# A fused attention and expert kernel: one weight loaded and split first, the weight fold moved behind the first scores, all job places set anew

## The chip, the cores and the metric

The kernel runs on the 8 cores of one Trainium2 chip. Each core does 2 of the 16 sequences, and no core waits for another. The metric is the device time in microseconds of the slowest core. Times are the median of several runs.

## The reference, cut to what matters

```python
def mha(xq, xk, xv, Wq, bq, Wk, bk, Wv, bv, Wo, bo, causal):      # 16 heads of 16
    q, k, v = xq @ Wq + bq, xk @ Wk + bk, xv @ Wv + bv            # per head
    scores = q @ k.T / sqrt(16)
    if causal: scores = where(tril, scores, min)
    return softmax(scores) @ v @ Wo + bo
h   = mha(layernorm(x), layernorm(x), layernorm(x), *layer1, causal=True)
x   = x + mha(h, ctx, ctx, *layer2, causal=False)
y   = layernorm(x)
w   = top-2 of (y @ W_gate + b_gate), kept as values at their experts   # 8 experts
out = x + sum_e w[e] * (relu(y @ W1[e] + b1[e]) @ W2[e] + b2[e])
```

x and ctx are 16 x 256 x 256 in float32, all weights are 256 x 256.

## The kernel before, in words

A core holds two sequences, and attention is done in four units: A0 and A1 (first layer, sequence 0 and 1), B0 and B1 (second layer). Each unit has 16 heads in two halves of 8. Products of activations and weights keep float32 accuracy by splitting each operand into a high part (rounded to the fast matmul type) and a low part (what is left), and by three matmuls: high x high, high x low, low x high. So each weight that comes from memory is split once: ACT copies the high part (`weight_high`, L523), and DVE (`weight_low`, L666) or POOL (L503) subtracts for the low part; POOL_SPLITS (L116) says which weights POOL does.

The queries and keys of a unit are not multiplied in three matmuls. They are stacked on the 128 partitions as four blocks of 16 elements a head: high, low, high for queries, high, high, low for keys, so that one matmul with 128 rows does the whole sum. The fourth block holds zeros or -1 and, later, the row maxima: the matmul for the shifted, transposed scores subtracts the maximum by itself. DMAs move the staged parts into the stacks: `fill_keys` (L351) issues six of them on SP's queue, four for the high and two for the low parts, `fill_queries` (L369) three on SP's queue. For unit A0 the three query copies go out on ACT's queue (`first_queries`, L554). The stacks' -1 rows are memsets on POOL (`set_minus`, L448), for which `fill_keys` waits.

The work on all engines is laid out by hand in ticks. In each tick PE does, in this order: the score of one head (S_START gives the first tick of each half unit), the shifted transposed score of one head (T_START), the products with the values (VALUES_AT), and the jobs of JOBS_AT, each a few matmuls into one of three banks: transposed rows (xt, ht), queries and keys of half the heads (q1, k1, q2, k2), values (v1, v2), maxima (mt), heads back to rows (hd, ot), output projection (wo), gate and experts (gate, gt, wt, bw, w1, w2). `fold` multiplies Wo1 of the first layer by Wq2 of the second into one weight, and `foldb` gives the bias that belongs to it. Behind the jobs come WARM_AFTER matmuls on zeros, and there are WARM_UP ahead of the first tick (`keep_warm`, L866). DVE takes the row maximum of each score (`row_max`, L693), ACT the exponent (`exponent`, L535), POOL sets the causal triangle to zero (L513). ACT and DVE empty the banks in the tick of the job, or one tick later if the job is in LATE (L132).

Weights are loaded in pairs (512 KB) by SP: `load_weights` (L330) at the start and at the ticks of LOADS_AT. SP works in order: a DMA with a wait holds up all DMAs behind it. In the kernel before, SP issues first, without a wait: the rows of sequence 0, the first pair (WQ1 and WK1), the identity, the biases, the rows of sequence 1, the second pair (WV1 and WK2), the causal mask, `rows` (three bias rows spread over the partitions) and the two weights of the fold. Then come the tick loop's: the stacks of A0, and behind them (CTX_LOAD, tick -2) the contexts, the third pair (WV2 and WO2) and `load_gate` (L347). The contexts, the first pairs and the fold's weights lie in `prob` until the first exponent writes there, so `exponent` of head 0 waits for `ctx_split` of both sequences and for foldb (L540). `split_gate` (L458) is POOL's split of the gate weights and of b2; it waits for their loads.

Each engine runs its own list of instructions in order and meets the others through semaphores. So a wait holds up all that stands behind it on the same engine.

## Time and profile before

| | |
|---|---|
| median of 3 runs | 164.32 us (164.27 to 166.46) |
| the profiled execution | 163.76 us |
| its span, slowest core (core 4) | 162.0 us (the 8 cores: 158.8 to 162.0) |
| PE, matmuls | 148.4 us busy (92%) x1220 |
| DVE | 104.9 us (65%) x324 |
| ACT | 93.6 us (58%) x186 |
| POOL | 73.2 us (45%) x89 |
| DMA | 15.10 MB, mean 93 GB/s |

Times of the trace count from the start of a core's span. Busy time of PE is modelled: two matmuls that follow one another overlap in the records, so in the timeline the spacing of starts tells more than the durations. In the chain of waits the pieces do not overlap. L12 is line 12 of the kernel before.

### The profile page before, as it was taken

The numbers are of one execution on the slowest core, as the hardware profiler recorded it, in microseconds if no ns is written. First come the engines' busy times: TensorE is split into PE (matmuls) and PEld (weight loads), VectorE is DVE, ScalarE is ACT, GpSimd is POOL, SyncE is SP. The second block draws the span as 40 slices with busy tenths as digits, with TensorE's granted clock in tenths as the row PEclk, the third lists the DMA queues.
The fourth block names the chain that finished last, engine by engine and source line by source line (L and its number), as shares of the span: only waits on it lengthen the run. The fifth ranks groups of instructions, "written<-read, shape, count | busy, mean of one in ns | idle before, by whom it ended". The sixth has DMA issues, their size and how long they took to land.

```text
span 162.0 us, 3395 instructions; the slowest of 8 cores (158.8 to 162.0 us)
## 1 busy us (share of the span) xinstructions
PE 148.4 (92%) x1220; PEld 128.7 (79%) x1220; DVE 104.9 (65%) x324; ACT 93.6 (58%) x186; POOL 73.2 (45%) x89
## 2 busy tenths in 40 slices
PE   6969869849979999999999999999999999999991
PEld 5759659838758788768868775889999999999990
DVE  5477549948899936998698756315766737542442
ACT  7444433555866978646697668694433544646330
POOL 8778823597896975606000001036333433633500
PEclk9999999995999999999999999999999999999999
DMA  3895979952243635751410000000000000200001
GB/s 100 194 270 161 282 169 298 308 198 49 89 151 116 196 130 192 259 155 52 164 36 0 2 6 2 0 0 4 0 0 4 2 0 0 69 0 0 0 4 65
DMA packets 15324, 15.10 MB, mean 93 GB/s; under 512 B 1771, under 2 KB 14411, under 8 KB 15307
## 3 DMA queue, kind: packets, MB, share of 16 engines
q1 hardware_dynamic: 14795, 14.03, 29.4%
q10 hardware_dynamic: 512, 0.85, 1.6%
q8 instruction: 10, 0.16, 0.5%
q14 instruction: 7, 0.06, 0.1%
HBM read 7.98 MB, written 0.52 MB: 52 GB/s over the span
## 4 chain that ended last, share of the span: by engine, by line
PE 69%; DMA 11%; DVE 7%; SPq 4%; ACT 3%; issue 2%; ACTq 0%; DVEq 0%
PE g_bank L878 22%; PE s_bank L878 11%; PE t_bank L1055 9%; PE s_bank L1042 8%; PE o_bank L1076 8%; DMA prob<-in_ctxT 4%; DMA prob<-in_watt 4%; PE g_bank L886 4%; DMA sums<-in_w 3%; SPq L365 3%; DVE mx L702 2%; PE g_bank L997 2%; SPq L389 1%; PE g_bank L1003 1%; DVE w_down L672 1%
## 5 line engine op out<-in xcount | busy, mean ns | idle before, releaser
L544 ACT ACTIVATE prob<-t_bank 128x384 f32<-128x384 f32 (+1 forms) x64 | 32.8, 543 | 11.0 <-PE t_bank L1055 9.4
L1042 PE MATMUL s_bank<-stack_k,stack_q 128*128 128x256 f32 x128 | 29.6, 317 | 5.1 <-DVE mx L709 3.1
L1042 PEld LDWEIGHTS s_bank<-stack_k,stack_q 128*128 128x128 f32 x128 | 20.2, 195 | 10.8 <-DVE mx L709 3.7
L1055 PE MATMUL t_bank<-stack_q,stack_k 128*128 128x256 f32 x128 | 26.6, 299 | 0.4 <-DMA stack_q<-mrow 0.3
L518 POOL TENSOR_TENSOR staging_q<-raw_own,staging_q 128x512 fp32r<-128x512 f32 x10 | 12.9, 1293 | 23.1 <-ACT staging_q L618 22.9
L702 DVE TENSOR_REDUCE mx<-s_bank 128x2 f32<-128x512 f32 x32 | 20.7, 685 | 2.7 <-PE s_bank L1042 2.5
L1055 PEld LDWEIGHTS t_bank<-stack_q,stack_k 128*128 128x128 f32 x128 | 20.0, 197 | 2.6 <-ACT prob L544 1.6
L878 PE MATMUL g_bank<-act_t,w_up 128*128 128x256 f32 x132 | 17.7, 285 | 0.0
L878 PEld LDWEIGHTS g_bank<-act_t,w_up 128*128 128x128 f32 x132 | 16.5, 191 | 0.7 <-issue 0.4
L513 POOL TENSOR_SCALAR_AFFINE_SELECT prob<-prob 128x256 f32<-128x256 f32 x32 | 13.7, 444 | 4.6 <-ACT prob L544 4.3
L1076 PE MATMUL o_bank<-prob,val 128*32 128x256 f32 (+1 forms) x256 | 15.4, 358 | 0.0
L709 DVE CUSTOM_DVE_ANT_0 s_bank<-s_bank,cst 128x256 f32<-128x256 f32 x32 | 14.8, 463 | 0.0
L442 POOL TENSOR_TENSOR rstd<-rstd,power 128x2 f32<-128x2 f32 x4 | 2.8, 699 | 25.9 <-DVE rstd L684 25.9
L793 DVE SCALAR_TENSOR_TENSOR sums<-g_bank,wexp,sums 128x256 f32<-128x256 f32 x20 | 8.7, 479 | 8.2 <-PE g_bank L878 8.0
L868 PE MATMUL o_bank<-staging_q 128*128 128x512 f32 x32 | 10.9, 479 | 1.4 <-POOL staging_q L446 1.4
L886 PE MATMUL g_bank<-act_t,w_att 128*128 128x256 f32 x72 | 10.1, 285 | 2.0 <-DVE act_t L731 2.0
L878 PE MATMUL g_bank<-w_down,staging_q 128*128 128x256 f32 x84 | 11.4, 285 | 0.0
L886 PEld LDWEIGHTS g_bank<-act_t,w_att 128*128 128x128 f32 x72 | 9.1, 190 | 2.8 <-DVE w_att L672 1.7
L518 POOL TENSOR_TENSOR o_t<-x_in,o_t 128x512 fp32r<-128x512 f32 x5 | 6.4, 1290 | 10.4 <-ACT o_t L618 10.4
L613 ACT ACTIVATE raw_own<-g_bank,bias 128x256 f32<-128x256 f32 x14 | 5.9, 471 | 8.5 <-PE g_bank L878 7.1
L706 DVE CUSTOM_DVE_ANT_0 s_bank<-s_bank,cst 128x128 f32<-128x128 f32 x32 | 9.6, 301 | 1.5 <-PE s_bank L1042 1.1
L878 PEld LDWEIGHTS g_bank<-w_down,staging_q 128*128 128x128 f32 x84 | 10.6, 192 | 0.0
(152 smaller groups left out, 285.4 us busy)
## 6 DMA issues: line engine op xcount, KB each, us to landing
stack_k<-w_down SPq DMA_DIRECT2D x24, 128.0 KB, 2.7
sums<-in_w SPq DMA_DIRECT2D x4, 512.0 KB, 4.5
raw_own<-in_w SPq DMA_DIRECT2D x4, 512.0 KB, 4.0
prob<-in_watt SPq DMA_DIRECT2D x3, 512.0 KB, 6.5
stack_q<-staging_q SPq DMA_DIRECT2D x12, 128.0 KB, 2.1
stack_q<-staging_q ACTq DMA_DIRECT2D x3, 256.0 KB, 4.4
stack_q<-staging_q SPq DMA_DIRECT2D x3, 256.0 KB, 3.4
x_in<-in_x SPq DMA_DIRECT2D x2, 256.0 KB, 4.3
```

What stands on the lines that cost most here:

```text
L513: nc.gpsimd.affine_select(out=diagonal, in_=diagonal, compare_op=ALU.is_ge, fill=0.0, base=0, pattern=[[0, 2], [1, P]], channel_multiplier ...
L518: nc.gpsimd.tensor_tensor(hid[number % HIDDEN][:, LO], relu[number % HIDDEN][:], hid[number % HIDDEN][:, HI], ALU.subtract).then_inc(hid_l ...
L544: nc.scalar.activation(prob[:, h % HALF, low:], t_bank[n % 2][:, low:], ACT.Exp, scale=HD ** -0.5) \
L702: nc.vector.tensor_reduce(mx[q][:, :, col:col + 1], s[:, :].rearrange("p (c k) -> p c k", c=2), AX.X, ALU.max).then_inc(max_done, 1)
L706: nc.vector.tensor_tensor_reduce(out=s[:, 0:P], in0=s[:, 0:P], in1=cst[:, CAUSAL + P:CAUSAL + 2 * P], scale=1.0, scalar=-3e38, op0=ALU.add ...
L709: nc.vector.tensor_tensor_reduce(out=s[:, S:2 * S], in0=s[:, S:2 * S], in1=cst[:, CAUSAL:CAUSAL + 2 * P], scale=1.0, scalar=-3e38, op0=ALU ...
L868: nc.tensor.matmul(o_bank[:], zeros[:, 0:P], zeros, start=True, stop=True)
L878: last = nc.tensor.matmul(g[:, o * D:(o + 1) * D], still[:, a, c, o * P:(o + 1) * P], moving[:, b, c, :], start=(c == 0 and a == b), stop= ...
L886: last = nc.tensor.matmul(g[:, 0:S], weights[:, a, c, o * P:(o + 1) * P], data[:, b, c, :], start=(c == 0 and a == b), stop=(c == C2 - 1 a ...
L1042: return nc.tensor.matmul(s_bank[g % 2][:, c * S:(c + 1) * S], stack_q[q][:, at(h), c * P:(c + 1) * P], stack_k[q][:, at(h), h % 2, :], st ...
L1055: return nc.tensor.matmul(t_bank[n % 2][:, col:col + S], stack_k[u % B][:, at(h), h % 2, c * P:(c + 1) * P], stack_q[u % B][:, at(h), :], ...
L1076: last = nc.tensor.matmul(o_bank[32 * i:32 * i + 32, lo:base + S], val[q][:, c, h, :], src, start=(c == 0), stop=(c == 1), skip_group_chec ...
```

## The change

The first pair is cut in two loads: WK1 first, then identity and biases, then WQ1 on a semaphore of its own; only WK1 is split ahead of the ticks, WQ1 at tick -19. `raw_place` puts the two where the pair had them. The loads of `rows`, of the fold's weights and of the first expert pair (pair 3) become entries of the tick loop (ticks -7, -3 and -1); contexts, third pair and gate go from tick -2 to -4. The fold goes from tick -3 to tick 7, its bias to tick 9. One key product of sequence 1 goes from tick -1 to tick 0. The second half of unit A0's scores starts at tick 8 instead of 9. `split_gate` goes from tick 10 to tick -5 of POOL. POOL_SPLITS gains weights 4, 14 and 16 and loses 15. Ahead of the ticks there are 14 warm-up matmuls instead of 20; of those in ticks there are 26 instead of 12. The other places shift by a few ticks.

```diff
--- before.py
+++ after.py
@@ -74,27 +74,27 @@
 
 
 
-S_START = (0, 9, 17, 25, 43, 53, 63, 71)
-T_START = (13, 22, 30, 41, 58, 66, 75, 84)
+S_START = (0, 8, 17, 25, 43, 53, 63, 71)
+T_START = (13, 22, 30, 41, 57, 66, 75, 84)
 BOTH_HALVES = (0, 1)
-WARM_UP = 20
-WARM_AFTER = {-19: 6, 3: 1, 4: 1, 5: 1, 6: 1, 7: 1, 8: 1}
+WARM_UP = 14
+WARM_AFTER = {-19: 8, -5: 2, -4: 1, -3: 1, -2: 2, -1: 1, 2: 2, 3: 2, 4: 1, 8: 2, 13: 1, 16: 1, 19: 2}
 S_AT = {start + i: 8 * m + i for m, start in enumerate(S_START) for i in range(HALF)}
 T_AT = {start + i: 8 * m + i for m, start in enumerate(T_START) for i in range(HALF)}
 
 
 
 JOBS_AT = {
-    -19: [("xt", 0)], -5: [("k1", 0)], -4: [("k1", 1)],
-    -3: [("q1", 0), ("q1", 1), ("xt", 1), ("foldb", 0), ("fold", 0)], -1: [("k1", 2), ("k1", 3)],
-    1: [("v1", 0)], 3: [("q1", 2)], 4: [("q1", 3)], 6: [("v1", 1)],
-    9: [("mt", 0)], 10: [("k2", 0)], 11: [("k2", 1)], 17: [("mt", 1)], 25: [("mt", 2)], 27: [("hd", 0)],
-    29: [("ot", 0)], 32: [("hd", 1)], 34: [("mt", 3), ("ot", 1), ("k2", 2)], 35: [("q2", 0)],
-    37: [("k2", 3), ("q2", 1)], 40: [("v2", 0)], 46: [("hd", 2)], 49: [("ot", 2)], 54: [("mt", 4), ("hd", 3)],
-    56: [("ot", 3)], 58: [("q2", 2)], 60: [("q2", 3)], 61: [("v2", 1), ("mt", 5)], 70: [("hd", 4)], 72: [("mt", 6)],
-    73: [("ot", 4)], 76: [("hd", 5)], 78: [("ot", 5)], 80: [("mt", 7), ("wo", 0)], 87: [("ht", 0), ("hd", 6)],
+    -19: [("xt", 0)], -6: [("k1", 0)], -5: [("k1", 1)], -4: [("q1", 0)], -3: [("q1", 1), ("xt", 1)], -1: [("k1", 2)],
+    0: [("k1", 3)], 1: [("v1", 0)], 3: [("q1", 2)], 4: [("q1", 3)], 6: [("v1", 1)], 7: [("fold", 0)], 8: [("mt", 0)],
+    9: [("foldb", 0)], 10: [("k2", 0)], 11: [("k2", 1)], 17: [("mt", 1)], 25: [("mt", 2)], 27: [("hd", 0)],
+    29: [("ot", 0)], 32: [("hd", 1)], 33: [("ot", 1), ("mt", 3)], 35: [("k2", 2), ("q2", 0)], 36: [("k2", 3)],
+    40: [("v2", 0)], 41: [("q2", 1)], 46: [("hd", 2)], 49: [("ot", 2)], 53: [("mt", 4)], 54: [("hd", 3)],
+    56: [("ot", 3)], 58: [("q2", 2)], 60: [("v2", 1)], 61: [("q2", 3), ("mt", 5)], 70: [("hd", 4)], 71: [("mt", 6)],
+    73: [("ot", 4)], 76: [("hd", 5)], 78: [("ot", 5)], 80: [("mt", 7)], 81: [("wo", 0)], 87: [("hd", 6), ("ht", 0)],
     90: [("w1", 0), ("ot", 6)], 91: [("gate", 0), ("w1", 1)],
-    92: [("w1", 2), ("gt", 0), ("w2", 0), ("w1", 3), ("w2", 1), ("w1", 4), ("hd", 7), ("w2", 2), ("ot", 7), ("w2", 3)],
+    92: [("w1", 2), ("gt", 0), ("w2", 0), ("w1", 3), ("w2", 1), ("w1", 4), ("hd", 7), ("w2", 2), ("ot", 7),
+         ("w2", 3)],
     93: [("w1", 5), ("wt", 0), ("wo", 1)], 95: [("bw", 0)], 96: [("w1", 6)],
     97: [("w2", 4), ("w2", 5), ("ht", 1), ("w1", 7), ("w2", 6), ("gate", 1), ("w1", 8), ("gt", 1), ("w2", 7),
          ("w1", 9), ("w1", 10), ("w2", 8), ("w1", 11), ("wt", 1), ("w2", 9)],
@@ -105,34 +105,35 @@
 JOBS = [(t, name, number) for t in sorted(JOBS_AT) for name, number in JOBS_AT[t]]
 
 VALUES_AT = {
-    21: [0], 24: [1], 29: [2], 30: [3], 35: [4], 42: [5], 48: [6], 52: [7], 62: [8], 68: [9], 73: [10], 74: [11],
-    83: [12], 85: [13], 88: [14], 92: [15],
+    21: [0], 23: [1], 29: [2], 30: [3], 38: [4], 42: [5], 48: [6], 51: [7], 62: [8], 68: [9], 73: [10], 74: [11],
+    82: [12], 85: [13], 89: [14], 92: [15],
 }
 
 
-WEIGHTS = [("att", n) for n in (WQ1, WK1, WV1, WK2, WV2, WO2)] + [(m, e) for e in range(E) for m in ("up", "down")]
+WEIGHTS = [("att", n) for n in (WK1, WQ1, WV1, WK2, WV2, WO2)] + [(m, e) for e in range(E) for m in ("up", "down")]
 ATT_PAIRS = 3
-EARLY_SPLITS = 2
-POOL_SPLITS = {3, 5, 6, 7, 8, 9, 10, 13, 15, 17, 18, 19}
+EARLY_SPLITS = 1
+POOL_SPLITS = {3, 4, 5, 6, 7, 8, 9, 10, 13, 14, 16, 17, 18, 19}
 LOWS_LATER = 1
 SPLITS_AT = {
-    -3: [2], 2: [3], 8: [4, 5], 9: [6], 12: [7], 15: [8], 18: [9], 20: [10], 21: [11], 27: [12], 29: [13], 32: [14],
-    34: [15], 38: [16, 17], 54: [18], 56: [19], 59: [20], 67: [21],
+    -19: [1], -3: [2], -1: [3], 4: [4, 5, 6, 7], 13: [8], 18: [9], 20: [10], 21: [11], 27: [12], 29: [13], 30: [14],
+    31: [15], 36: [16], 38: [17], 57: [18], 58: [19], 59: [20], 67: [21],
 }
-LOADS_AT = {5: [3], 12: [4], 17: [5], 21: [6], 25: [7], 35: [8], 38: [9], 54: [10]}
-
-LN1_STATS, LN1_NORM = -5, -3
-CTX_SPLIT = (3, 7)
-CTX_LOAD, GATE_SPLIT, B2_REST = -2, 10, 13
-FOLDED_BIAS = 15
-KEYS_FILL = (35, 56)
-RESIDUAL = (25, 30)
-LN2_VAR, LN2_NORM = (84, 96), (85, 97)
+LOADS_AT = {-1: [3], 5: [4], 9: [5], 26: [6], 28: [7], 35: [8], 38: [9], 55: [10]}
+
+LN1_STATS, LN1_NORM = -9, -4
+CTX_SPLIT = (1, 5)
+ROWS_LOAD, FOLD_LOAD = -7, -3
+CTX_LOAD, GATE_SPLIT, B2_REST = -4, -5, 6
+FOLDED_BIAS = 9
+KEYS_FILL = (33, 54)
+RESIDUAL = (25, 31)
+LN2_VAR, LN2_NORM = (86, 94), (86, 95)
 
 LATE = {
-    ("bw", 0), ("bw", 1), ("hd", 1), ("hd", 4), ("k1", 0), ("k1", 1), ("k1", 3), ("k2", 0), ("k2", 1), ("k2", 2),
-    ("ot", 2), ("ot", 6), ("ot", 7), ("q1", 2), ("q1", 3), ("q2", 1), ("q2", 3), ("v1", 0), ("v2", 0), ("v2", 1),
-    ("w2", 9), ("w2", 13), ("wo", 0), ("wo", 1),
+    ("bw", 0), ("bw", 1), ("fold", 0), ("foldb", 0), ("hd", 4), ("hd", 6), ("k1", 0), ("k1", 1), ("k1", 3), ("k2", 0),
+    ("k2", 1), ("k2", 3), ("ot", 2), ("ot", 6), ("ot", 7), ("q1", 0), ("q1", 2), ("q2", 0), ("v1", 0), ("v1", 1),
+    ("v2", 1), ("w2", 9), ("w2", 13),
 }
 FREE_TICK = max(S_AT) + 1
 TICKS = range(min(JOBS_AT), max(JOBS_AT) + 2)
@@ -255,6 +256,7 @@
         const_in, rows_in, ctx_loaded, fold_in, gate_in, b2_in = (
             sem(n) for n in ("const_in", "rows_in", "ctx_loaded", "fold_in", "gate_in", "b2_in"))
         x_loaded = [sem(f"x_loaded{q}") for q in range(B)]
+        queries_in = sem("queries_in")
         w_in = [sem(f"w_in{j}") for j in range(len(WEIGHTS) // 2)]
 
         filled_q = [sem(f"filled_q{f}") for f in range(2)]
@@ -302,7 +304,8 @@
             return raw_early[j] if j < RAW_EARLY else raw[j % RAW_PLACES]
 
         def raw_place(n):
-            return raw_pair(n // 2)[:, n % 2]
+            kind, i = WEIGHTS[n]
+            return raw_pair(n // 2)[:, i % 2 if kind == "att" else n % 2]
 
         def natural(w):
 
@@ -398,16 +401,15 @@
                 sp.dma_start(out[q].rearrange("(t p) d -> p t d", p=P), acc[q]).then_inc(out_stored, DMA_INC)
 
             load_x(0)
-            load_weights(0)
+            sp.dma_start(raw_pair(0)[:, WK1], watt[WK1].rearrange("(c p) n -> p c n", p=P)).then_inc(w_in[0], DMA_INC)
             sp.dma_start(cst[:, 0:P], const[:, 0:P]).then_inc(ident_in, DMA_INC)
             sp.dma_start(bias[:], bcol).then_inc(bias_in, DMA_INC)
+            sp.dma_start(raw_pair(0)[:, WQ1], watt[WQ1].rearrange("(c p) n -> p c n", p=P)).then_inc(queries_in, DMA_INC)
             sp.dma_start(q_bias[:, 0, :], bcol[:, BQ1:BQ1 + 2].rearrange("(w g) c -> g w c", w=PAIRS)) \
                 .then_inc(q_bias_in, DMA_INC)
             load_x(1)
+            sp.dma_start(cst[:, P:NCONST], const[:, P:NCONST]).then_inc(const_in, DMA_INC)
             load_weights(1)
-            sp.dma_start(cst[:, P:NCONST], const[:, P:NCONST]).then_inc(const_in, DMA_INC)
-            sp.dma_start(rows[:], brow.partition_broadcast(P)).then_inc(rows_in, DMA_INC)
-            load_fold()
             for tick in TICKS:
                 for _, name, number in jobs_at(tick - 1):
                     if name == "k1" and number % 2:
@@ -424,6 +426,10 @@
                             .then_inc(q_bias_in, DMA_INC)
                 if B2_REST == tick:
                     b2_rest()
+                if ROWS_LOAD == tick:
+                    sp.dma_start(rows[:], brow.partition_broadcast(P)).then_inc(rows_in, DMA_INC)
+                if FOLD_LOAD == tick:
+                    load_fold()
                 if CTX_LOAD == tick:
                     load_ctx()
                     load_weights(2)
@@ -521,7 +527,10 @@
         @block.scalar
         def _(act):
             def weight_high(n):
-                act.wait_ge(w_in[n // 2], DMA_INC)
+                if WEIGHTS[n] == ("att", WQ1):
+                    act.wait_ge(queries_in, DMA_INC)
+                else:
+                    act.wait_ge(w_in[n // 2], DMA_INC)
                 for later, name, count in ((WK2, "k1", 2 * B), (WV2, "v1", B), (WO2, "q1", 2 * B)):
                     if WEIGHTS[n] == ("att", later):
                         act.wait_ge(done[name], count)
```

## Rows read from the trace of the kernel before

**Rows 1.** The page: busy tenths of PE and its granted clock, 40 slices of 4.05 us.

```profile
PE   6969869849979999999999999999999999999991
...
PEclk9999999995999999999999999999999999999999
```

**Rows 2.** The chain that ended last, core 4: start us, us, what.

```profile
1.31 6.54 DMA prob<-in_watt
7.87 1.16 ACT w_att L531
...
11.55 1.69 PE g_bank L886 x12
...
13.82 0.62 SPq L365
...
17.27 1.37 SPq L365
18.68 7.28 DMA prob<-in_ctxT
...
29.61 4.67 DMA sums<-in_w
...
61.23 1.44 PE g_bank L878 x12
```

**Rows 3.** PE in order of time, core 4: start, us, line, out<-in, [idle before].

```profile
8.26 0.60 PE L893 MATMUL g_bank<-cst,res 128*128 128x128 f32 x4
...
15.27 1.01 PE L955 MATMUL g_bank<-bias,prob 128*128 128x1 f32 x8
16.14 1.97 PE L948 MATMUL g_bank<-prob 128*128 128x256 f32 x8
...
21.75 0.75 PE L1042 MATMUL s_bank<-stack_k,stack_q 128*128 128x256 f32 x4 [1.25 <-DMA stack_k<-w_down]
...
36.51 0.51 PE L1042 MATMUL s_bank<-stack_k,stack_q 128*128 128x256 f32 x2 [1.98 <-DVE mx L709]
36.85 0.60 PE L1055 MATMUL t_bank<-stack_q,stack_k 128*128 128x256 f32 x2
```

**Rows 4.** Span and mean granted clock of each core.

```profile
core 3: 160.3 us, clock 1.000
core 4: 162.0 us, clock 0.989
```

**Rows 5.** PE in order of time on core 3: second and third shifted score.

```profile
35.87 0.40 PE L1055 MATMUL t_bank<-stack_q,stack_k 128*128 128x256 f32 x2
...
36.85 0.41 PE L1055 MATMUL t_bank<-stack_q,stack_k 128*128 128x256 f32 x2
```

**Rows 6.** POOL in order of time, core 4: last memset, gate split, subtractions.

```profile
9.45 1.80 POOL L451 MEMSET stack_k<- 64x2048 f32 x1
...
31.30 1.74 POOL L506 TENSOR_TENSOR w_att<-raw_own,w_att 128x512 fp32r<-128x512 f32 x1
...
33.33 0.20 POOL L462 CAST wg_flat<-wg_raw 128x16 fp32r<-128x16 f32 x1
...
35.00 1.27 POOL L506 TENSOR_TENSOR w_up<-sums,w_up 128x512 fp32r<-128x512 f32 x1
```

**Rows 7.** DVE in order of time, core 4: statistics, normalising, a subtraction.

```profile
11.29 0.77 DVE L677 BATCH_NORM_STATS2 stats<-x_in 128x6 f32<-128x256 f32 x2
...
13.45 0.88 DVE L689 SCALAR_TENSOR_TENSOR res<-x_in,mv,rstd 128x256 f32<-128x256 f32 x2
...
31.19 0.70 DVE L672 TENSOR_TENSOR w_att<-raw_own,w_att 128x512 fp32r<-128x512 f32 x1
```

**Rows 8.** ACT's queue, core 4: the three query copies of unit A0.

```profile
15.25 2.09 ACTq L563 DMA_DIRECT2D stack_q<-staging_q  x3
```

**Rows 9.** SP's queue in order of time, core 4: the third pair.

```profile
19.80 0.55 SPq L335 DMA_DIRECT2D raw_own<-in_watt  x1
```

**Rows 10.** DMA issues, core 4: KB each, us from issue to landing (third pair).

```profile
raw_own<-in_watt SPq DMA_DIRECT2D x1, 512.0 KB, 8.2
```

## The prediction

> **What bounds the kernel now.** I read the slices of the page first: PE is at 9 tenths from the twelfth slice on, but at 4 to 9 in the first eleven, and the granted clock shows one slice at 5 [rows 1]. So what is left to win lies in the first 45 us. The chain of waits says what fills them on core 4, the slowest: the load of the first weight pair from 1.31 to 7.85 us; its split on ACT and DVE; the first key products at 11.55; six key copies that SP issues from 13.82 to 18.64; the context load that SP can issue only behind them (18.68, landed at 25.96); and the load of the first expert pair, issued at 29.61 and landed at 34.28 [rows 2]. PE in order of time shows what that means: the first score starts at 21.75, and ahead of 36.51 PE sat idle 1.98 us on a row maximum, because DVE waited for ACT and ACT for that last load [rows 3]. The second shifted score (T1; T0 and T2 are the ones beside it) starts at 36.85.
>
> T1 is a good mark for the rest. Core 4 ends at 162.0, 125.15 after it; core 3 ends at 160.3, and its T1 is at 35.87, so 124.43 [rows 3 to 5]. Core 3 kept a mean clock of 1.000, core 4 0.989 [rows 4]: I put the 0.7 us between them down to the half clock that followed the idle time. After T1 the cores do the same work at nearly the same pace, so I forecast T1 and add 124.4, or 125.15 if the clock falls.
>
> **To the first key copy.** The pair (512 KB) landed at 7.85 [rows 2]. The key weights alone are half of it and go first: they land between 4.6 (half of the 6.54 us) and 7.85; I take 6. Splitting them alone takes one copy of 1.16 from ACT, and as long a subtraction from DVE, out of the way of the transposed rows [rows 2]. The transposes started at 8.26 [rows 3], with the identity constant queued behind the pair; it now stands behind half of it and the warm-up products are 14 instead of 20, so they start between 6.5 and 8.26; I take 7. Transposes, copy and subtraction at some 0.6 each, as the row of the transposes: key products at 8.9, two of them 1.69 [rows 2], done at 10.6, and with a bias copy of some 0.5 (the first key copy of before went out 0.58 after them) 11.1. But fill_keys also waits for POOL's memset of the -1 rows, which ended at 11.25 and has the same work ahead of it [rows 6]. So the first key copy goes out at 11.3 instead of 13.82. With the late ends it is 12.4.
>
> **To the first score.** Four copies of the high part take 2.5 us at the spacing of the rows (13.82 to 18.64 for six, with slow last ones) [rows 2], to 13.8. The low part waits for DVE, which now has more ahead of it: the query weights' subtraction (query weights land about where the pair did, some 8.4; ACT copy 1.16, DVE as long: done at 10.7), then the statistics of the second sequence's rows and POOL's power, 2.16 (11.29 to 13.45) with the first key remainder beside the power, and 0.88 of normalising [rows 7], then the second key remainder of some 0.5: 14.3. The last two copies are issued by 15.6, 3.0 earlier than before. Queries: their two remainders end on DVE at 15.3, the third copy on ACT's queue goes out by 16.0; before, the three went out from 15.25 to 17.34 [rows 8]: 1.3 earlier. Before, the score came 3.1 after SP's last issue and 4.4 after ACT's. That gives 18.7 and 20.4 now; between them I take 19.7. Lower bound 18.3: SP issues all six without a wait, 0.65 each from 11.3, and 3.1 after that. Upper bound 20.8: the first copy goes out at 12.4, its late end. Gain 2.05 us.
>
> **From there to T1: PE.** This is where the change gives back. Before, the fold (1.97) and its bias (1.01) ran at 15.27 to 18.11 [rows 3], where PE had nothing else. Now both are behind the first score, and so is one more key product, 0.72 (half of 12 in 1.44 [rows 2]). PE's list from the first score to T1 is, at 0.12 per product of 256 columns: 15 score pairs 3.6, T0 0.24, key 0.72, two value products 2.88, two queries 1.44, fold and bias 2.98, the maxima's transposes 0.3, two second-layer keys 1.44, eight warm-up products of 512 columns 1.9. Sum 15.5. Before it was 11.3 (no key, no fold, six warm-ups), in a stretch of 15.1 (36.85 - 21.75). So 3.8 us of slack, two of them the idle time on the load, get used up: PE becomes the bound, T1 = 19.7 + 15.5 = 35.2, against 36.85. The expert load is now issued from about tick -1 and no longer behind the queries of unit 1, so that stall goes, and with PE always fed I expect no half clock.
>
> **What is late next: POOL.** split_gate moves from tick 10 to tick -5 and waits there for the gate load, which comes behind contexts and the third pair. POOL works in order, so everything behind it waits too: the low parts of weights 3, 4, 5, 6, 7 and of both contexts, and the first exponent waits for the second of these. The third pair landed at 28.0 (19.8 + 8.2, [rows 9, 10]), 6.25 after the first score, of which some 1.3 was SP issuing late; I take 5.0, so 24.7. Then the gate split, 1.67 (33.33 to 35.00), and seven subtractions of 1.27 [rows 6], 8.9: 35.3 with 0.1 of waits. The exponent's 0.5 on top lets T2 go at 35.8; after T1 at 35.2 it would go at 36.2 anyway, at core 3's spacing of 0.98 [rows 5]. Covered, by 0.4 us. If the cover goes, every later microsecond of the gate load is one of span.
>
> The price of a POOL subtraction is 1.27 alone and 1.74 in the row that starts beside a DVE subtraction of 0.70 at 31.19 [rows 6, 7]; seven at 1.74 would be 12.2. I take 1.27: the slower row needs a DVE subtraction beside it, and with weight 4's low part moved to POOL none stands beside these seven.
> The Trainium skill (SBUF — State Buffer, "SBUF: two separate sides") says that VectorE and GpSimd share one pair of ports as an exclusive lock, which a VectorE instruction takes against GpSimd's reads only with two SBUF inputs or in a two-port mode. By that rule row maxima and remainders, which read PSUM, cost POOL nothing, and the sum stays at 8.9; by the slower row it would be 12.2 and POOL would set T2 at 39.1. The two rows agree with the rule as far as they go.
>
> **Other edits.** Rows, fold and first expert pair behind the contexts: 2.1 MB, of which the last lands some 8 us after the first score; the fold product comes up on PE at 8.1 and so is just fed; ACT's copies of weights 6 and 7 wait for the pair and delay the fold's copy to about 10.7, where PE has just ended the fold. Nothing, with 2 us against it if the loads are slower. Weights 14 and 16 to POOL and 15 to DVE, in a stretch where PE is the bound [rows 1]: 0, within 0.5 either way. Three late warm-ups (ticks 16 and 19): 0 to 0.7; I take 0.3. The other job places shift by one to four ticks: 0, within 1 either way, as each window of PE there is nearly full.
>
> **Sum.** 35.2 + 124.4 + 0.3 = 159.9 us of span, for 162.0. The profiled execution took 163.76, 1.76 over its span: 161.7. The median of the runs shown, 164.32, is 0.56 above that execution: 162.2.
>
> **The rivals.** *POOL becomes the bound, and the kernel gets slower.* One mechanism: the gate load lands no earlier than before, at 28.0, since fold and expert pair share the rings with it. Then 28.0 + 1.7 + 8.9 = 38.6 for the first exponent and T2 at 39.1, for 37.8 before (36.85 and 0.98); PE sits idle before it, so the clock falls as before: +1.3, 165.6 us. With the subtractions at 1.74 it is +4.6, 168.9. It decides from a gate landing of about 26.7 on. For it: a wait early in an in-order engine, and a load behind 1 MB. Against: contexts are issued 3 us earlier. Chance 0.18 (0.05 of it beyond 2%).
> *The whole head start is kept.* The first score comes at its lower bound, 18.3, PE keeps to its list with no bubble, T1 at 33.8, late warm-ups and moved jobs cost nothing or give 0.3: 33.8 + 124.1 = 157.9, so 160.2 us. For it: the early PE rows are idle time that can only go. Against: DVE's longer list ahead of the low parts. Chance 0.22.
> *The stacks do not come earlier.* The rows load stands ahead of the stacks' copies as before (its tick, -7, has no wait of SP ahead of it), and so does the second pair; the rings, not the issues, set the landing, and the low parts are ready earlier but land at 21.5. Then T1 is at 37.0, the clock stays: 37.0 + 124.7 = 161.7, 164.0 us. Against: the six issues and three issues took the time from 13.82 to 18.64, not the rings alone. Chance 0.15.
>
> **How the numbers follow.** My forecast, 162.2 us, has 0.45; its own range is 161.0 to 163.6. About 2% is what a measurement of this kernel can tell from no change; faster by more than that is below 161.0, slower above 167.6. Faster: the second rival: 0.22. Slower: the far end of the first, 0.05. Within 2%: 0.73. The range reaches down to just below the second rival, 159.8, and up to the near end of the first, 165.6.
>
> **What would show it.** Right: first key copy at 11.3 and first score near 19.7 on the slowest core; T1 15 to 16 us later with PE nearly always busy; the second context's low part on POOL done at about 35; no slice at half clock. Wrong: PE waiting on the first exponent (POOL), ACT's first expert copy waiting for its load, the fold product waiting for fold_raw, or the time after T1 not 124 to 125 us: then the moved jobs did something that I priced at zero.

## The result, and the profile after

The changed kernel took 165.73 us (median of 12, 164.97 to 167.04) beside 164.60 for the kernel before on the same chip: a ratio of 1.0081 [1.0058, 1.0104]. It is a little slower, not 1.3% faster as forecast; 162.2 us was 3.5 too low, and the top of the range (165.6) just under the result. The ratios of this document leave out executions in which the cores of one die ran longer at a lower clock, while its times are medians over all executions, so those of e5 (one such of six) and e12 (two of six, its ratio rough) lie higher than their ratios. The profiled execution took 165.48, its span on the slowest core, 7, is 163.7. The page's slices (PE's busy tenths and granted clock, 4.09 us each):

```profile
PE   6995599987979899999999999999999999999991
...
PEclk9999559999999999999999999999999999999999
```

I had forecast that the half clock would go. It moved instead, from the tenth slice [rows 1] to the fifth and sixth, 16.4 to 24.6, and all eight cores have it (mean clock 0.968 to 0.979; before, 0.984 to 1.000). Busy time by stretch on core 7 (us, then PE's busy time with its count, PEld, DVE, ACT and POOL, then PE's clock, DMA share and GB/s):

```profile
12.00:16.00 4.00, 2.62 (x17) 1.82 (x15) 2.30 (x6) 1.01 (x3) 3.91 (x3) 1.00 0.60 162
16.00:20.00 4.00, 2.04 (x7) 1.57 (x7) 1.29 (x2) 1.24 (x3) 3.20 (x4) 0.63 0.97 261
20.00:24.00 4.00, 3.84 (x18) 3.88 (x19) 2.37 (x10) 1.29 (x3) 0.00 (x0) 0.52 1.00 254
```

PE was busy 2.62 and 2.04 of 4.00 us; the clock fell in the second of these stretches, and in the third, where the scores start, it is near 0.5, the level of 1.2 GHz. The fold and its bias had stood in that stretch [rows 3]. PE in order of time, core 7:

```profile
17.41 1.62 PE L895 MATMUL g_bank<-act_t,w_att 128*128 128x256 f32 x6 [1.97 <-DVE act_t L740]
...
20.16 0.77 PE L1051 MATMUL s_bank<-stack_k,stack_q 128*128 128x256 f32 x2 [0.70 <-DMA stack_q<-staging_q]
...
22.43 2.22 PE L887 MATMUL g_bank<-w_att,act_t 128*128 128x256 f32 x12
...
30.01 1.97 PE L957 MATMUL g_bank<-prob 128*128 128x256 f32 x8
...
38.09 0.50 PE L1064 MATMUL t_bank<-stack_q,stack_k 128*128 128x256 f32 x2 [0.71 <-DMA stack_q<-mrow]
...
38.90 0.40 PE L1064 MATMUL t_bank<-stack_q,stack_k 128*128 128x256 f32 x2
```

The first score came at 20.16 (forecast 19.7, before 21.75 [rows 3]), the second shifted score, T1, at 38.90 (forecast 35.2). What stands ahead of it the chain of waits shows (start, us, what):

```profile
11.70 0.62 SPq L368
...
21.35 10.53 DMA sums<-in_w
...
32.44 0.62 ACT w_down L542
33.05 0.52 ACT act_t L671
33.57 0.48 ACT w_att L597
34.05 0.27 ACT mrow L607
34.34 3.70 DMA stack_q<-mrow
```

The first key copy went out at 11.70, near the forecast 11.3 (13.82 before [rows 2]). Then the first expert pair took 10.5 us to land; on this core ACT's copies of weights 6 and 7 (L542, from `sums`) waited 0.80 for it, and behind them, in ACT's order, stand the fold's copy (L597) and the maxima's row (L607), whose 8 KB took 3.70 us to land. On the other seven cores the pair was there in time. There the four copies of weights 4 to 7, which the change puts together at tick 4, began only when PE's second value product of the first layer (L887) was done, 1.73 to 1.74 after ACT had come to them. ACT in order of time, core 7 and core 0:

```profile
31.90 0.63 ACT L542 ACTIVATE w_up<-sums 128x512 fp32r<-128x512 f32 x1 [0.80 <-DMA sums<-in_w]
```

```profile
31.43 1.15 ACT L542 ACTIVATE w_att<-raw_own 128x512 fp32r<-128x512 f32 x2 [1.74 <-PE g_bank L887]
32.48 0.61 ACT L542 ACTIVATE w_up<-sums 128x512 fp32r<-128x512 f32 x1
33.01 0.61 ACT L542 ACTIVATE w_down<-sums 128x512 fp32r<-128x512 f32 x1
...
34.52 0.36 ACT L607 ACTIVATE mrow<-g_bank 8x256 fp32r<-8x256 f32 x1
```

POOL in order of time on core 7:

```profile
27.89 0.20 POOL L468 CAST wg_flat<-wg_raw 128x16 fp32r<-128x16 f32 x1 [8.63 <-DMA wg_raw<-in_wg]
...
29.49 1.27 POOL L512 TENSOR_TENSOR w_att<-prob,w_att 128x512 fp32r<-128x512 f32 x1
...
36.92 1.26 POOL L505 TENSOR_TENSOR act_t<-prob,act_t 128x512 fp32r<-128x512 f32 x1
```

The gate landed here at 27.9, as late as in my first rival, and the second context's low part ended at 38.18. But the first shifted score ended only at 38.59, so POOL was covered by 0.4 us all the same: both came 3 to 4 us later than forecast.

### The profile page after: what moved, and what is told of

It is laid out like the page before. It is cut to its first block, busy times and chain, and to the rows that moved or that the text cites. A ratio compares the mean times of both kernels' runs of the same rounds, so it can differ in the third digit from the quotient of the medians.

```text
span 163.7 us, 3412 instructions; the slowest of 8 cores (161.9 to 163.7 us)
## 1 busy us (share of the span) xinstructions
PE 151.1 (92%) x1228; PEld 131.4 (80%) x1228; DVE 104.2 (64%) x322; ACT 93.6 (57%) x186; POOL 75.0 (46%) x91
## 4 chain that ended last, share of the span: by engine, by line
PE 73%; DMA 9%; DVE 6%; SPq 6%; ACT 3%; issue 2%; POOL 0%; DVEq 0%; ACTq 0%; POOLq 0%
PE g_bank L887 22%; PE s_bank L887 11%; PE t_bank L1064 8%; PE o_bank L1085 8%; PE s_bank L1051 8%; DMA sums<-in_w 6%; PE o_bank L877 5%; PE g_bank L895 4%; SPq L368 2%; DVE mx L711 2%; DMA stack_q<-mrow 2%; PE g_bank L1006 2%; PE g_bank L1012 1%; DVE w_down L681 1%; SPq L338 1%
## 5 line engine op out<-in xcount | busy, mean ns | idle before, releaser
L553 ACT ACTIVATE prob<-t_bank 128x384 f32<-128x384 f32 (+1 forms) x64 | 33.0, 543 | 11.9 <-PE t_bank L1064 10.4
L1064 PEld LDWEIGHTS t_bank<-stack_q,stack_k 128*128 128x128 f32 x128 | 19.3, 189 | 3.8 <-ACT prob L553 2.1
L887 PE MATMUL g_bank<-act_t,w_up 128*128 128x256 f32 x132 | 17.7, 285 | 0.0
L887 PEld LDWEIGHTS g_bank<-act_t,w_up 128*128 128x128 f32 x132 | 16.5, 191 | 0.7 <-issue 0.4
L877 PE MATMUL o_bank<-staging_q 128*128 128x512 f32 x40 | 14.4, 482 | 1.4 <-POOL staging_q L452 1.4
L519 POOL TENSOR_SCALAR_AFFINE_SELECT prob<-prob 128x256 f32<-128x256 f32 x32 | 13.2, 429 | 5.5 <-ACT prob L553 5.3
L718 DVE CUSTOM_DVE_ANT_0 s_bank<-s_bank,cst 128x256 f32<-128x256 f32 x32 | 14.9, 465 | 0.0
L895 PE MATMUL g_bank<-act_t,w_att 128*128 128x256 f32 x72 | 11.9, 308 | 2.5 <-DVE act_t L740 2.0
L895 PEld LDWEIGHTS g_bank<-act_t,w_att 128*128 128x128 f32 x72 | 10.5, 212 | 3.6 <-issue 2.6
L887 PE MATMUL g_bank<-w_down,staging_q 128*128 128x256 f32 x84 | 11.4, 285 | 0.0
L524 POOL TENSOR_TENSOR o_t<-x_in,o_t 128x512 fp32r<-128x512 f32 x5 | 6.5, 1290 | 10.4 <-ACT o_t L627 10.4
L877 PEld LDWEIGHTS o_bank<-staging_q 128*128 128x128 f32 x40 | 8.9, 239 | 2.9 <-POOL staging_q L452 1.4
```

The source lines that it names most:

```text
L519: nc.gpsimd.affine_select(out=diagonal, in_=diagonal, compare_op=ALU.is_ge, fill=0.0, base=0, pattern=[[0, 2], [1, P]], channel_multiplier ...
L524: nc.gpsimd.tensor_tensor(hid[number % HIDDEN][:, LO], relu[number % HIDDEN][:], hid[number % HIDDEN][:, HI], ALU.subtract).then_inc(hid_l ...
L553: nc.scalar.activation(prob[:, h % HALF, low:], t_bank[n % 2][:, low:], ACT.Exp, scale=HD ** -0.5) \
L718: nc.vector.tensor_tensor_reduce(out=s[:, S:2 * S], in0=s[:, S:2 * S], in1=cst[:, CAUSAL:CAUSAL + 2 * P], scale=1.0, scalar=-3e38, op0=ALU ...
L877: nc.tensor.matmul(o_bank[:], zeros[:, 0:P], zeros, start=True, stop=True)
L887: last = nc.tensor.matmul(g[:, o * D:(o + 1) * D], still[:, a, c, o * P:(o + 1) * P], moving[:, b, c, :], start=(c == 0 and a == b), stop= ...
```

## The experiments

Each was timed beside the kernel before on the same chip (its medians there: 164.19 to 164.75). Positions are read from PE in order of time on all eight cores of the profiled execution: the first score (S0) and the fold behind it as medians over the cores, T1 as earliest, median and slowest, and the rest of the span behind T1 as median.

| run | median us | ratio to before | S0 | S0 to fold | fold to T1 | T1 | rest |
|---|---|---|---|---|---|---|---|
| before | 164.60 | | 20.95 | ahead of S0 | | 33.81, 35.26, 36.85 | 124.7 |
| after | 165.73 | 1.0081 [1.0058, 1.0104] | 20.16 | 10.50 | 7.91 | 37.37, 38.50, 39.25 | 124.6 |
| e1 | 166.17 | 1.0088 [1.0061, 1.0116] | 20.23 | 10.02 | 7.68 | 36.97, 38.04, 38.65 | 124.6 |
| e2 | 165.39 | 1.0039 [1.0006, 1.0072] | 20.14 | 10.37 | 7.28 | 36.85, 37.89, 38.46 | 124.8 |
| e3 | 164.84 | 1.0007 [0.9976, 1.0039] | 20.34 | 8.46 | 8.30 | 36.27, 37.53, 38.64 | 124.9 |
| e4 | 164.06 | 0.9948 [0.9917, 0.9980] | 20.00 | 8.59 | 7.36 | 35.30, 36.12, 37.12 | 124.9 |
| e5 | 167.08 | 1.0134 [1.0068, 1.0200] | 23.60 | ahead of S0 | | 34.59, 37.87, 39.70 | 126.1 |
| e6 | 164.34 | 0.9995 [0.9962, 1.0027] | 21.39 | ahead of S0 | | 34.53, 35.81, 37.12 | 125.3 |
| e7 | 166.46 | 1.0109 [1.0054, 1.0165] | 20.28 | 8.29 | 7.39 | 35.80, 36.05, 36.44 | 127.2 |
| e8 | 164.09 | 0.9969 [0.9937, 1.0000] | 20.06 | 8.39 | 7.46 | 35.21, 36.16, 38.00 | 125.2 |
| e9 | 163.95 | 0.9964 [0.9922, 1.0005] | 20.27 | 8.30 | 7.28 | 35.40, 36.04, 36.97 | 125.3 |
| e10 | 164.80 | 0.9995 [0.9969, 1.0021] | 20.23 | 8.37 | 7.51 | 34.95, 36.53, 37.24 | 124.9 |
| e11 | 169.42 | 1.0341 [1.0299, 1.0383] | 20.12 | 10.29 | 7.37 | 37.16, 37.77, 38.13 | 128.5 |
| e12 | 168.49 | 1.0186 [1.0120, 1.0252] | 20.04 | 8.15 | 7.28 | 35.35, 35.95, 36.63 | 127.1 |
| e13 | 165.70 | 1.0083 [1.0056, 1.0110] | 20.09 | 9.88 | 7.37 | 36.60, 37.58, 38.16 | 125.0 |
| e14 | 164.22 | 0.9999 [0.9968, 1.0030] | 19.94 | 8.65 | 7.36 | 35.62, 35.89, 37.38 | 124.9 |

**e1, POOL's early wait.** The gate split and the rest of b2 at their old ticks:

```diff
-CTX_LOAD, GATE_SPLIT, B2_REST = -4, -5, 6
+CTX_LOAD, GATE_SPLIT, B2_REST = -4, 10, 13
```

> split_gate back to tick 10 (and the b2 copy to 13), nothing else undone. Theory A (ACT: the copies of weights 6 and 7 wait for the late expert load, and the second context, the fold's copy, the first maxima row and its DMA stand behind them): the first shifted score T0 stays where it is (36.6 to 38.4 over the cores), time 165.7 within 0.4. Theory B (POOL: the wait for the gate load delays the second context's low part, for which the first exponent waits): POOL ends that part at 35 instead of 38, and the time falls by 1.5 to 2, to about 164. Theory C (PE: its longer list after the first score, part of it at half clock): 165.7 as well.

No faster. My first rival's mechanism isn't what lost the time: T1 came about 0.5 earlier, the half clock is there as in the changed kernel (lowest mean clock of a core 0.974), and PE still waits for the maxima's row on all eight cores (0.23 to 0.65).

**e2, ACT's order.** The copies of weights 6 and 7 behind the maxima's row:

```diff
- ... 4: [4, 5, 6, 7], 13: [8], ...
+ ... 4: [4, 5], 10: [6, 7], 13: [8], ...
```

> Only the two expert copies (weights 6 and 7) go from tick 4 to tick 10, so that nothing but they waits for the expert load. Theory A: the maxima row's DMA goes out at 31 to 32.5 instead of 33 to 35, T0 comes at 36 to 36.8, time 164.0 to 164.6. Theory B: the second context's low part comes before weights 6 and 7 on POOL too, 2.5 us earlier, so it allows the same gain; e1 tells the two apart. Theory C: PE's list still has its half clock and its fold: gain at most 0.7, time 165.0 or more.

The time from the fold to T1 fell from 7.91 to 7.28, and PE no longer waited for the row: 0.6 of T1. The ratio fell by 0.4%, though the two intervals overlap. ACT's wait for PE's value product stands as it was; what left its place ahead of the row are the two copies themselves, 1.04 us.

**e3, the clock.** Fourteen warm-up products more, all ahead of the first score:

```diff
- ... -3: 1, -2: 2, -1: 1, 2: 2, ...
+ ... -3: 1, -2: 10, -1: 7, 2: 2, ...
```

> Only 14 more warm-up products at ticks -2 and -1, in PE's idle time ahead of the first score, to keep the full clock there. Theory C: no slice at half clock near 16 to 25 us, PE's list some 2 us shorter, time 163.7 to 164.3. Theories A and B: the first eight ticks run faster, but T0 still waits for the maxima row's DMA or the exponent for POOL: 165.7 within 0.5.

The same three stretches on core 7:

```profile
12.00:16.00 4.00, 3.19 (x19) 2.61 (x19) 2.15 (x6) 1.23 (x3) 3.94 (x3) 1.00 0.68 194
16.00:20.00 4.00, 3.67 (x18) 2.51 (x17) 1.29 (x2) 0.86 (x3) 3.06 (x4) 1.00 0.87 250
20.00:24.00 4.00, 3.79 (x30) 3.73 (x31) 3.00 (x15) 2.01 (x4) 0.00 (x0) 1.00 0.99 280
```

PE was busy 3.67 of 4.00 before the scores, and every core's mean clock is 0.995 or more. The stretch from the first score to the fold fell by 2.0 us, from 10.50 to 8.46. Only half of that reached T1. With PE earlier, ACT came to the copies of weights 6 and 7 before their load was there, and waited for it on all eight cores (0.36 to 1.95); the fold waited for its own load on four (0.20 to 1.32). ACT on core 0:

```profile
31.48 0.63 ACT L542 ACTIVATE w_up<-sums 128x512 fp32r<-128x512 f32 x1 [1.93 <-DMA sums<-in_w]
```

**e4, both edits of e2 and e3.**

> e2 and e3 together. If A and C are two bounds that hide one another, the gain is more than the sum of the two: T0 at 34 to 35.5, time 162.5 to 163.5. If A alone counts, as e2. If B counts, T0 is early but the first exponent waits for POOL at 35.5 or later, and the time is as in e2.

T1 came 2.4 earlier than in the changed kernel, and the time is 0.5% below the kernel before. A core that waited for nothing from its first score to T1, 0, and the slowest one, 3 (PE in order of time):

```profile
19.86 0.47 PE L1051 MATMUL s_bank<-stack_k,stack_q 128*128 128x256 f32 x2 [0.35 <-DMA stack_q<-staging_q]
...
28.02 1.89 PE L957 MATMUL g_bank<-prob 128*128 128x256 f32 x8
...
35.30 0.40 PE L1064 MATMUL t_bank<-stack_q,stack_k 128*128 128x256 f32 x2
```

```profile
20.46 0.47 PE L1051 MATMUL s_bank<-stack_k,stack_q 128*128 128x256 f32 x2
...
29.77 1.97 PE L957 MATMUL g_bank<-prob 128*128 128x256 f32 x8 [1.00 <-DMA prob<-in_watt]
...
37.12 0.40 PE L1064 MATMUL t_bank<-stack_q,stack_k 128*128 128x256 f32 x2
```

Core 0 runs the list of PE in 15.44 us (15.5 in the prediction) and has T1 at 35.30 (35.2). Core 3 starts 0.6 later and waits 1.0 for the fold's weights.

**e5, the fold back ahead of the scores**, with its load ahead of the key copies (on e2's order of ACT, with six warm-up products more than the changed kernel):

```diff
- ... -3: [("q1", 1), ("xt", 1)], ... 7: [("fold", 0)], ... 9: [("foldb", 0)], ...
+ ... -3: [("q1", 1), ("xt", 1), ("foldb", 0), ("fold", 0)], ...
-ROWS_LOAD, FOLD_LOAD = -7, -3
+ROWS_LOAD, FOLD_LOAD = -7, -7
```

> e4 with the fold and its bias back at tick -3 and its load back ahead of the stacks (11 of the 17 added warm-ups are taken out again, the fold stands in their place). If the fold's 2.98 us on PE behind the first score, and the wait for its load, are what gives the head start back: T0 comes 11.5 to 12 after the first score instead of 14.5 to 15.7, the first score at 20 to 21, T1 at 33 to 34, time 161.0 to 162.5. Rival (the place of the fold is free, since DVE or the loads bound those ticks anyway): 163.5 to 164.5, as e4.

Missed at the median: the first score came at 23.6. On core 1, PE's rows in order of time:

```profile
16.57 1.65 PE L964 MATMUL g_bank<-bias,prob 128*128 128x1 f32 x8 [1.91 <-issue]
18.07 3.76 PE L957 MATMUL g_bank<-prob 128*128 128x256 f32 x8
...
25.55 0.40 PE L1051 MATMUL s_bank<-stack_k,stack_q 128*128 128x256 f32 x2
```

PE's row names no releaser ("issue"), but the times do. The fold's load was issued at 6.1 and landed 8.5 to 10.4 later, and on every core PE starts the bias product within 0.2 us of that landing (core 1: 16.5 and 16.57). The rival, that PE waited for ACT to empty a bank, is out: on seven cores PE started before ACT was done with it. On core 1 PE sat idle 1.91 for the load, the granted clock was 0.50 from 18 to 22, the fold took 3.76 instead of 1.97, and the scores stand behind it. On cores 2 and 3, where the load was there at 14.9 and 14.6, the fold took 1.97, the first scores came at 20.73 and 20.45 and T1 at 35.01 and 34.59, 14.1 to 14.3 behind them: below every core of e4, though not the 33 to 34 that I expected. So the fold's early place is paid where its load is late, and that is on most cores.

**e6, only the first load and split**, with all places of the kernel before:

```diff
- ... (WQ1, WK1, WV1, WK2, WV2, WO2) ...
+ ... (WK1, WQ1, WV1, WK2, WV2, WO2) ...
+ROWS_LOAD, FOLD_LOAD = -19, -19
```

> The kernel before with its own places, and only this part of the change: the key weights loaded alone and first, the query weights on their own semaphore and split at tick -19. If that part is what brings the head start: first key copy near 11.5 on all cores, for 11.9 to 14.3; first score at 19.5 to 20.5, T1 14.0 to 14.4 later, time 162.5 to 163.3. Rival (the start is bound by the loads and their rings, so the early split is worth nothing): 164.3 to 165.0.

No gain. The key copies went out at 11.95 to 12.93 (11.9 to 14.3 before), but the first score came no earlier (21.39, for 20.95). On four cores PE waited for the query copies ahead of it (0.43 to 1.53). On the other four it waited for nothing: the fold, still ahead of the scores here, took 2.56 to 3.76 instead of 1.97, and on core 1 the granted clock was 0.50 from 16 to 20. So this part of the change alone brings nothing, and here too the clock takes a part of the head start.

**e7, e4 with the fold's load ahead of contexts, third pair and gate.**

```diff
-ROWS_LOAD, FOLD_LOAD = -7, -3
+ROWS_LOAD, FOLD_LOAD = -7, -4
```

> e4 with the fold's load ahead of the contexts instead of behind the gate load. If the fold product waits for its load on most cores (it starts at 28.0 to 29.8 in e4, 8.1 to 9.6 after the first score): it starts 8.1 after the first score on all, T0 14.5 after it, time 163.2 to 163.8. Rival (the contexts, now later by about 1.7, take over, on ACT or on POOL): 164 to 165.

T1 came at 36.05, as in e4 (36.12) but closer together, and 2.3 us more than in e4 went behind it at the median. Core 7, POOL, SP's queue, ACT and PE in order of time:

```profile
32.47 2.53 POOL L512 TENSOR_TENSOR w_att<-raw_own,w_att 128x512 fp32r<-128x512 f32 x2
```

```profile
35.08 0.37 SPq L338 DMA_DIRECT2D raw_own<-in_w  x1
...
39.17 0.63 ACT L542 ACTIVATE w_up<-raw_own 128x512 fp32r<-128x512 f32 x1 [2.35 <-DMA raw_own<-in_w]
...
40.23 0.51 PE L1064 MATMUL t_bank<-stack_q,stack_k 128*128 128x256 f32 x2 [2.85 <-ACT prob L553]
```

The gate now landed at 28.4 (27.4 to 28.8 on the eight cores, 24.6 to 27.3 in e4), so POOL had subtracted weights 4 and 5 only at 35.0; SP could issue expert pair 4 into their place only then, and ACT's copy of weight 8 waited for it in front of the exponents (1.70 to 2.35 on the eight cores).

**e8, e4 with the gate split back** (the edits of e1, e2 and e3).

> This is e4 (copies of weights 6 and 7 at tick 10, warm-up products ahead of the first score) with the gate split and the rest of b2 back at ticks 10 and 13. Does POOL's early wait count once the two other losses are gone? Theory (PE's list and the fold's load bind there, POOL is covered): in e4 the first exponent came 0.4 after its score, with POOL done with the second context 2.3 before it; the one thing of POOL that shows is the load of expert pair 4, which SP issued at 31.79, only behind POOL's subtractions of weights 4 and 5, and for which ACT waited 0.6 at 36.37. So the second shifted score stays at 35.3 to 37.1, the wait of 0.6 goes, 163.5 to 164.1 us, ratio 0.991 to 0.996. Rival (POOL binds as my first rival priced it, 1.3 and more): 161.5 to 162.7, ratio below 0.988.

No different from e4. POOL's early wait costs nothing measurable as long as the gate lands as early as in these runs; e7, where it landed later, and e9 show what it costs then.

**e9, e7 with the gate split back.**

> This is e7 (e4 with the fold's load ahead of contexts, third pair and gate) with the gate split back at ticks 10 and 13. e7 reached the second shifted score at 35.8 to 36.4 and then lost 2 to 4 us more behind it than e4 (126.3 to 128.2 for 124.4 to 126.1). Theory: its gate landed at 27.4 to 28.8, so POOL subtracted weights 4 and 5 only until 35.0, SP issued pair 4's load behind that (35.08), ACT waited 2.35 for it between the first two exponents, and PE 2.85 for the second exponent. With the gate split back, POOL has those two weights done by 31 to 32, pair 4 is issued there and lands by 36.5, and the time behind the second shifted score is 124.3 to 125.3 again: 162.4 to 163.5 us, ratio 0.985 to 0.992. Rival (the rings, not POOL: pair 4's load is late because the loads behind the fold's all moved): pair 4 still lands after 38 and the time stays at 165 to 166.5, ratio above 1.002.

POOL had weights 4 and 5 done at 31.96 on core 0, SP issued pair 4 at 32.03, ACT's wait fell to 0.87, and the time behind T1 to 125.3: e7's loss was POOL's wait for the gate. The time, 163.95, is still half a microsecond above the range that I expected.

**e10, e9 with five warm-up products fewer** (ticks 2, 3, 4) and weight 8 copied at tick 15.

> This is e9 with the five warm-up products of ticks 2, 3 and 4 left out and the copy of weight 8 at tick 15 for 13. Theory (with loads and ACT out of the way PE's own list from the first score to the second shifted one binds): five products at 0.24 are 1.2 us, of which the maxima's DMA (it already showed 0.2 of wait on three cores of e7) takes some back; the second shifted score comes 0.5 to 1.2 earlier than in e9, and the time is 0.4 to 1.2 us below e9's. Rival (the loads bind: fold's load or the maxima's row): the second shifted score stays within 0.3 of e9's, the wait shows ahead of the fold or of the first shifted score, and the time is within 0.3 us of e9's.

T1 came no earlier (36.53, for 36.04 in e9), as the rival said. On core 0, ACT, DVE and PE in order of time:

```profile
27.02 0.63 ACT L671 ACTIVATE act_t<-prob 128x512 fp32r<-128x512 f32 x1 [4.57 <-DMA prob<-in_ctxT]
...
28.05 0.88 DVE L808 SCALAR_TENSOR_TENSOR staging_q<-g_bank,q_bias,staging_q 128x256 fp32r<-128x256 f32 x2 [2.11 <-ACT staging_q L645]
...
29.62 0.50 PE L1051 MATMUL s_bank<-stack_k,stack_q 128*128 128x256 f32 x2 [1.69 <-DVE mx L718]
```

ACT waits for the contexts, the copies of the queries wait behind that, DVE for these, and PE for DVE's row maximum. What PE saves, it waits for the loads. But the time is 0.85 above e9's, more than the rival allowed, and the time behind T1 is not longer at the median (124.9). In seven of the twelve executions a core has a mean clock of 0.990 or less, and these took 164.73 to 165.78; the other five took 163.71 to 164.47. In the profiled one core 0 is such a core: PE was busy 2.33 of 4 us from 44 to 48, and the granted clock was 0.57 in the four after that. In e9 three of eight executions have such a core; why more of them here stays open.

**e11, pair 4 behind the maxima's row.** On all eight cores of the changed kernel SP issued pair 4's 512 KB within 0.2 us of that row.

```diff
-LOADS_AT = {-1: [3], 5: [4], 9: [5], 26: [6], ...
+LOADS_AT = {-1: [3], 12: [4], 17: [5], 26: [6], ...
- ... 4: [4, 5, 6, 7], 13: [8], ...
+ ... 4: [4, 5, 6, 7], 16: [8], ...
```

> The changed kernel with the loads of expert pairs 4 and 5 at ticks 12 and 17 (as before) instead of 5 and 9, and the copy of weight 8 at tick 16 instead of 13. Question: why did the maxima's row (8 KB on ACT's queue) need 3.4 to 3.9 us in the changed kernel, where core 4 of before shows 2.4? Theory (a collision on the rings): on every core looked at of the changed kernel SP issued pair 4's 512 KB within 0.2 us of that row, in the kernel before 1.45 us after it. With pair 4 behind it the row lands 2.4 to 2.7 after its issue, the idle time of 0.5 to 0.9 ahead of the first shifted score goes, the second shifted score comes 0.5 to 0.9 earlier (36.6 to 38.4 on the eight cores), 164.8 to 165.3 us, ratio 1.001 to 1.006. Rival (the row is slow by itself): PE waits for it as in the changed kernel, 165.5 to 166.0.

PE's wait for the row went (the first shifted score 2.9 after the row's issue, its place in PE's list), and T1 came 0.7 earlier. But on core 7 pair 4 was now issued at 38.51, behind four bias copies that wait for the fold's bias, and ACT waited 3.16 for it (1.90 to 3.85 on the eight cores). PE sat idle 3.09 for the exponent behind it, and the granted clock was 0.81 and 0.76 in the two stretches of 4 us from 44 on: 3.9 us more behind T1. **e12** is e8 with the same edit, and lost in the same way (ACT waited 1.66 to 2.47):

> e8 (copies of weights 6 and 7 later, warm-up products, gate split back) with pairs 4 and 5 at ticks 12 and 17 and the copy of weight 8 at tick 16. In e8 two cores of eight had a maxima's row of 5.1 us and PE idle 1.4 to 1.5 ahead of the first shifted score, beside pair 4's load. Theory (collision): no core waits for that row any more, the second shifted score is at 35.2 to 37.0 on all cores, 163.2 to 163.9 us, ratio 0.990 to 0.995, the lowest of the versions tried. Rival (pair 4 now comes too late): ACT waits for it at the copy of weight 8, the time behind the second shifted score grows by 1 or more, 164.3 to 165.5.

**e13, pair 4 between the row and the bias copies.**

```diff
                     sp.wait_ge(read["foldb"], 1)
+                    load_weights(4)
```

> e11 with pair 4's load ahead of the four bias copies (behind their wait for the fold's bias, about 36.0) instead of behind them. Theory (collision, and e11's loss was the pair's own late issue): the second shifted score stays at e11's 37.2 to 38.1, pair 4 is issued at 35 to 36.2 and lands by 40.5, ACT waits for it less than 0.7 at the copy of weight 8, 124.5 to 125.3 follow: 164.3 to 165.3 us, ratio 0.998 to 1.005, below the changed kernel. Rival (a later pair 4 costs as much as the collision): ACT still waits 1 to 2 and the time is 165.7 to 167.

ACT waits no more for pair 4, T1 is 0.9 below the changed kernel's, and yet the time is the same. What came next is POOL, on seven of the eight cores here and on all eight of e11; in the changed kernel the same exponent waited for PE. ACT's first exponent, core 0 (the line is one further down here):

```profile
37.78 0.49 ACT L554 ACTIVATE prob<-t_bank 128x384 f32<-128x384 f32 x1 [0.62 <-POOL act_t L506]
```

The row alone is worth nothing that was measured: its wait covered POOL's. ACT's wait for pair 4, on which I had set the rival, is gone, and the time came out in the rival's range all the same (165.7 to 167). **e14** has all four repairs:

> e12 with pair 4's load ahead of the four bias copies: warm-up products, copies of weights 6 and 7 later, gate split back, and no load beside the maxima's row. Theory: second shifted score as in e12, 35.4 to 36.6, pair 4 issued at 33.5 to 34.5, landed by 39, ACT's wait for it below 0.5, 124.5 to 125.3 behind the mark on the slowest core: 162.9 to 163.9 us, ratio 0.990 to 0.996. Rival (the rings carry too much in this stretch, whatever the order): something else waits, the time is 164 to 165.5.

The rival's time held: level with the kernel before, and not below e4. ACT waits for pair 4 on no core any more; the fold waits for its load on five (0.24 to 0.81).

## Why the prediction was wrong

*To the first score: the position right, the gain not.* First key copy at 11.3 to 11.8 on the eight cores, for 11.3; first score 19.7 to 20.5, 20.16 at the median, for 19.7. The gain of 2.05 was counted from core 4, one of the late cores of before; between the medians it is 0.8 (20.95 to 20.16).

*PE's clock: the step that failed.* "With PE always fed I expect no half clock" looked only behind the first score. I had subtracted the fold and its bias from the stretch ahead of it and put nothing in their place; there PE was busy 2.0 to 2.6 of 4 us on core 7, the clock fell, and the scores began at 1.2 GHz: six products took 1.62 us there, and 0.87 at 11.40 on the same core. Shown by e3: with PE kept busy the clock stays, and the stretch to the fold is 2.0 us shorter.

*ACT's copies of weights 6 and 7: the second.* I wrote "Nothing, with 2 us against it if the loads are slower". The loads were slower (on core 7 the expert pair landed 11.7 after the first score, for "some 8"), but only core 7 waited for it, 0.80. What the term left out is the rest of ACT's order: the copies of weights 4 and 5 in front of them wait for PE's second value product, late by the clock, and the two copies themselves, 1.04 us, stand ahead of the fold's copy and the maxima's row. e2 takes these two away: 0.6 us at the median core. On core 7 it was 1.5 (8.89 from the fold to T1, for 7.4). The wait for the load that I had put at up to 2 us shows in e3, once the clock is mended: 0.36 to 1.95 on all eight cores.

*PE's list: the size was right, what it meant was not.* 15.5 us was 15.44 on the core of e4 that waited for nothing. But I set 35.2, a sum without waits, against 36.85, the T1 of the slowest core. The eight cores of before have it from 33.81 to 36.85, 35.26 at the median. Against that median the forecast's own terms hold no gain: PE's list without waits, 15.5, is 1.2 longer than the stretch that before took with its waits (14.3 between the medians), and the first score is only 0.8 earlier. e4, with both losses mended, has its median T1 at 36.12.

*POOL.* The gate landed between 24.5 and 27.9 on the eight cores, so my forecast (24.7) and my rival (28.0) were both met by some. The seven subtractions took 1.25 to 1.31 each, as I chose, and not 1.74. The Trainium skill (SBUF — State Buffer, "SBUF: two separate sides") says that VectorE keeps GpSimd from their shared ports only with two SBUF inputs or in a two-port mode; with DVE's row maxima, which read PSUM, running beside these subtractions, the trace agrees. The 0.1 of waits in the sum was wrong: on five cores, where the gate landed by 25.5, POOL waited 0.8 to 3.3 for ACT's copies of weights 4 and 5. "Covered, by 0.4" came out by luck, as PE was late itself: e1 and e8 show no cost, e13 shows POOL next in line.

*After T1: right.* 124.3 to 125.0, for 124.4 and 0.3; late warm-ups and moved jobs cost nothing visible. (In [rows 1] I was off by a slice: PE is at 9 tenths from the thirteenth on, the twelfth shows 7. No term hangs on it.)

For core 7 the sum is: 38.90 - 35.2 = 3.7, of which the first score 0.5, the stretch to the fold 1.75 (9.85 for 8.1), the stretch behind it 1.5.

*What e4 gained, and what stays open.* e4 measured 0.5% below the kernel before (the plain medians, 164.06 and 164.75, differ by 0.4%) while its T1 is no better. The two profiled executions are not alike: that of before took 163.76, below its median of 164.60, that of e4 164.87, above its own. The spans of all cores in the executions behind e4's ratio say where the gain is: the median core took 161.2 in e4 and 161.1 before, the slowest 162.5 and 162.8 (means over the executions). Before, on average six of the eight cores have a mean clock below 0.993, in e4 hardly any. So the typical core gained nothing, as its T1 says, and only the slowest came nearer to the others; that the clock alone does this is not shown. e8, e9 and e14, which keep the clock too, measured between 0.996 and 1.000, so I take all of them as level with the kernel before to within half a percent. e4 is the fastest ratio found.

## What to carry to other kernels

Set a sum of durations against an undisturbed core of the kernel before, and the slowest core against a slowest one: the first holds no waits, and the slowest holds the worst of eight. Where work is moved away from a stretch, read what the engine has left there: here PE's idle time ahead of the scores was paid for in the scores, with 2.0 us. A wait on one core is not yet the cause on the others: the load that core 7 waited for was in time on the other seven. And in an in-order queue look behind each early load: four times here (e3, e7, e11, e13) mending one wait let the next one show.

## What was not expected of the hardware

The maxima's row, 8 KB on ACT's queue, was waited for until 2.4 us after its issue on core 4 of the kernel before, 3.4 to 3.9 in the changed kernel and 5.1 on two cores of e8, where a load of 512 KB was issued within 0.2 us of it; with that load 1.8 us behind (e13), the row was there within 2.9. The Trainium skill (DMA: Bandwidth & Descriptors, "Queues, rings and completion order") says that each DMA engine takes turns, packet by packet, between the queue rows that have work for it; that a small row on one queue waits longer beside a large load on the other agrees with it, though no run here shows the packets.
